# A DLRM tower on one core: 40 instead of 30 product steps by rows, 62 steps per half, couples transposed two at a time, dummies in the head's waits

### What does this kernel compute?

```python
e = jnp.stack([tbl_0[ids[:, 0]], ..., tbl_31[ids[:, 31]]], axis=1)   # 512 x 32 x 64
rows, cols = np.triu_indices(32, k=1)
p, q = e[:, rows, :], e[:, cols, :]
pij = jnp.einsum('bpe,dpe,bpd->bp', p, kernel, q)                    # 512 x 496
z = pij @ W.T + b                                                    # 512 x 256
h = jnp.concatenate([z, dense_ctx], axis=1)
h = jnp.maximum(h @ W_top1 + b_top1, 0.0)
h = jnp.maximum(h @ W_top2 + b_top2, 0.0)
y = h @ W_top3
```

### What does the change do?

18 and 22 steps of the halves go by rows (30 before, 40 now), from an earlier step on; VectorE sums 14 of them, each placed behind the next group of TensorE's selector sums. The four "diags" steps per half become two, each of eight 64x64 matmuls in place of four 64x128, so a half has 62 steps, and 84 products in all go through the selector sums (98 before). The rows' sums of a half now fill two chunks of up to 128 rows (one before). Couples are transposed and copied out in twos from couple 12 (first half) and couple 2 (second half). At the end the dense part of the first MLP layer goes ahead of the late part of z, and that layer goes over all four outputs for each half of z. Dummy matmuls stand ahead of the waits for couples 2, 3, 4 and 6 of the first half (6, 6, 4, 6), and warm-ups go from 10 to 14. The row numbers come with the ids in one load, and the ids for the look-up as one contiguous row.

```diff
-ROW_BLOCKS = (((8, 1), (9, 1), (10, 1), (12, 1), (12, 2), (13, 1), (14, 1)),
-              ((6, 0), (7, 0), (8, 1), (9, 1), (10, 0), (11, 0), (12, 0), (13, 0)))
-ROW_FROM = (17, 8)
-ROW_TO = (45, 42)
+ROW_BLOCKS = (((8, 1), (9, 1), (10, 1), (11, 1), (12, 1), (12, 2), (14, 2), (15, 1), (15, 2)),
+              ((6, 0), (7, 0), (8, 1), (9, 0), (9, 1), (10, 0), (12, 0), (12, 1), (13, 2), (14, 1), (14, 2)))
+
+ROW_FROM = (15, 4)
 ROW_SLOTS = 6
 ROW_PARTS = 4
-DVE_ROWS = 2
-
-WARM_UPS = 10
+PART_STEPS = 1.0
+
+DVE_ROWS_AT = ((0, 3, 11, 15), (0, 2, 3, 7, 10, 12, 13, 14, 20, 21))
+
+WARM_UPS = 14
+
+KEEP_BUSY = {2: 6, 3: 6, 4: 4, 6: 6}
...
-MLP_AT = (4, 8, 10, 13, 17)
+MLP_AT = (1, 9, 28, 39, 42)
...
-COUPLE_LEAD = 3
+COUPLE_LEAD = 2
+
+TWO_FROM = (12, 2)
...
-            if n % 4 >= 2:
+            if n % 4 == 2:
+
                 steps.append(("pair", n, 4 * a, at, 0))
-                at += 2
-        steps += [("singles", 4 * a + 3, 4 * a, at, 0), ("diags", 4 * a + 3, 4 * a, at + 2, 0)]
+                at += 4
+                own_four = at - 2
+            elif n % 4 == 3:
+                steps.append(("pair", n, 4 * a, own_four, 0))
+        steps.append(("singles", 4 * a + 3, 4 * a, at, 0))
+        if a % 2:
+            steps.append(("diags", 4 * a + 3, 4 * a - 4, at + 2, 0))
         at += 4
     merged, taken = [], 0
     for x, step in enumerate(steps):
         merged.append(step)
-        due = taken < len(by_rows) and x >= ROW_FROM[h] + taken * (ROW_TO[h] - ROW_FROM[h]) // len(by_rows)
-        if due and by_rows[taken][1] <= step[1]:
+        if x >= ROW_FROM[h] and taken < len(by_rows) and by_rows[taken][1] <= step[1]:
             merged.append(by_rows[taken])
             taken += 1
...
-    return h == HALVES - 1 and BY_ROWS[h].index(i) >= len(BY_ROWS[h]) - DVE_ROWS
+    return BY_ROWS[h].index(i) in DVE_ROWS_AT[h]
...
-                due(base + i + 1, "reduce", h, i, 0)
+                sums_at = [k for k in after if k > base + i and any(item[0] == "sums" for item in after[k])]
+                due(min(sums_at + [HALVES * N_STEPS - 1]), "reduce", h, i, 0)
             else:
                 for q in range(ROW_PARTS):
-                    reduced = max(reduced, base + i) + 1
-                    due(min(reduced, HALVES * N_STEPS - 1), "reduce", h, i, q)
-        rows_due = min(max(base + BY_ROWS[h][-1] + 2, reduced) + 1, HALVES * N_STEPS - 1)
...
-        at = -1
-        for c in range(LOOKED_UP if h == 0 else 0, COUPLES):
-
-            near = h == 0 and c < NEAR
+        at, c = -1, LOOKED_UP if h == 0 else 0
+        while c < COUPLES:
+
+            near, count = h == 0 and c < NEAR, 2 if c >= TWO_FROM[h] else 1
             at = max(h * N_STEPS + first_steps(h)[c] - (1 if near else COUPLE_LEAD), at)
             behind = [k for k in range(at - 2, at + 1) if any(item[0] == "sums" for item in after.get(k, []))]
-            due(at if near or not behind else behind[-1], "couple", h, c)
+            due(at if near or not behind else behind[-1], "couple", h, c, count)
+            c += count
     plan = [("lookup", 0, c) for c in range(LOOKED_UP)]
...
-    plan += end[:-1] + [("z_early", last), end[-1], ("z_late", last), ("h1", last, 0), ("h1", last, 1), ("h2", last),
-                        ("y", last)]
+    plan += end[:-1] + [("z_early", last), end[-1], ("dense", last, 0), ("dense", last, 1), ("z_late", last),
+                        ("h1", last, 0), ("h1", last, 1), ("h2", last), ("y", last)]
...
-            act.dma_start(row_of[:, :], row_numbers).then_inc(row_of_loaded, 16)
-            act.dma_start(ids_all, ids_t.unsqueeze(0).broadcast_to([P, 2 * LOOKED_UP, HB])
+            act.dma_start(ids_all.rearrange("p f b -> p (f b)"), ids_t.broadcast_to([P, 2 * LOOKED_UP * HB])
...
-            def transpose_couple(h, c):
-                u = TP_USES.index(("couple", h, c))
-                pe.wait_ge(gathered[h][c], 16 * 2 * HBT)
+            def transpose_couples(h, first, count):
+                u = COUPLE_USE[h, first]
                 if u:
 
                     pe.wait_ge(tp_taken, u)
-                for b in range(HBT):
-                    last = nc.tensor.transpose(ps[:, TP, b * P:(b + 1) * P],
-                                               emb[:, h * HBT + b, 2 * c * D:2 * (c + 1) * D], ident[:, :])
+                for _ in range(KEEP_BUSY.get(first, 0) if h == 0 else 0):
+                    nc.tensor.matmul(ps[:, TP, 0:P], ident[:, :], ident[:, :], start=True, stop=True)
+                for x in range(count):
+                    c = first + x
+                    pe.wait_ge(gathered[h][c], 16 * 2 * HBT)
+                    for b in range(HBT):
+                        last = nc.tensor.transpose(ps[:, TP, x * HB + b * P:x * HB + (b + 1) * P],
+                                                   emb[:, h * HBT + b, 2 * c * D:2 * (c + 1) * D], ident[:, :])
                 last.then_inc(transposed, 1)
...
+                elif kind == "diags":
+                    for x, couples in enumerate(groups_of(step)):
+                        for half, c in enumerate(couples):
+                            other = slice((1 - half) * D, (2 - half) * D)
+                            w_at = own_at * P + x // 2 * P + x % 2 * D
+                            last = nc.tensor.matmul(t[half * D:(half + 1) * D, x % 2, x // 2 * HB:(x // 2 + 1) * HB],
+                                                    kw[other, w_at:w_at + D], et[other, c, cols(h)],
+                                                    start=True, stop=True)
...
-                elif kind == "h1":
+                elif kind == "dense":
                     wait_slot(*item)
                     pe.wait_ge(dense_ready, 3)
                     for m in (2 * item[2], 2 * item[2] + 1):
-                        to = banks(*item)[:, m % 2, 0:HB]
-                        nc.tensor.matmul(to, dense_w[:, m * P:(m + 1) * P], dense_x[:, cols(h)], start=True, stop=False)
-                        for kk in range(ZM):
-                            pe.wait_ge(z_ready[h][kk], 1)
-                            mm = nc.tensor.matmul(to, w1_sb[:, kk, m * P:(m + 1) * P], z[:, kk, :],
+                        nc.tensor.matmul(banks(*item)[:, m % 2, 0:HB], dense_w[:, m * P:(m + 1) * P],
+                                         dense_x[:, cols(h)], start=True, stop=False)
+                elif kind == "h1":
+
+                    at_once = h == HALVES - 1
+                    for kk in (item[2:] if at_once else range(ZM)):
+                        pe.wait_ge(z_ready[h][kk], 1)
+                        for m in range(H1M) if at_once else (2 * item[2], 2 * item[2] + 1):
+                            mm = nc.tensor.matmul(banks("dense", h, m // 2)[:, m % 2, 0:HB],
+                                                  w1_sb[:, kk, m * P:(m + 1) * P], z[:, kk, :],
                                                   start=False, stop=(kk == ZM - 1))
-                        mm.then_inc(h1_summed, 1)
+                            if kk == ZM - 1:
+                                mm.then_inc(h1_summed, 1)
                 elif kind == "h2":
                     wait_slot("h2", h)
                     for kk in range(H1M):
@@ -733,6 +784,8 @@
     w = _np.concatenate([a["L0_rec_W"], _np.zeros((D1, 1), k.dtype)], axis=1)
```

More of the change, by code:

```diff
@@ L104 @@
 BY_ROWS = [[i for i, s in enumerate(steps) if s[0] == "rows"] for steps in STEPS]
-FILLS = 2
-SUM_CHUNKS = 2 * FILLS
+FILLS = [-(-len(summed) // FILL_STEPS) for summed in SUMMED]
+SUM_CHUNKS = 2 * max(FILLS)
 ROWS = [16 * len(blocks) for blocks in ROW_BLOCKS]
@@ L114, in chunks_of @@
     rows = [(SUM_CHUNKS + c, min(P, ROWS[h] - c * P)) for c in range(-(-ROWS[h] // P))]
-    return [(c, P) for c in range(SUM_CHUNKS - 2)] + rows + [(c, P) for c in range(SUM_CHUNKS - 2, SUM_CHUNKS)]
+    early = 2 * FILLS[h] - 2
+    return [(c, P) for c in range(early)] + rows + [(c, P) for c in range(early, early + 2)]
 def row_place(h, i):
@@ L147, in due @@
         after.setdefault(step, []).append(item)
-    last, reduced = HALVES - 1, 0
+    last, reduced = HALVES - 1, 0.0
     for h in range(HALVES):
@@ L186, in make_plan @@
     end = [item for step in sorted(after) if step >= HALVES * N_STEPS for item in after[step]]
-    plan += end[:-1] + [("z_early", last), end[-1], ("z_late", last), ("h1", last, 0), ("h1", last, 1), ("h2", last),
-                        ("y", last)]
+    plan += end[:-1] + [("z_early", last), end[-1], ("dense", last, 0), ("dense", last, 1), ("z_late", last),
+                        ("h1", last, 0), ("h1", last, 1), ("h2", last), ("y", last)]
     return plan
 PLAN = make_plan()
-SLOT_USES = [item for item in PLAN if item[0] in ("step", "z_early", "h1", "h2", "y")]
+SLOT_USES = [item for item in PLAN if item[0] in ("step", "z_early", "dense", "h2", "y")]
 TP_USES = [item for item in PLAN if item[0] in ("lookup", "couple", "rows_out")]
@@ L198 @@
 ACT_ROWS = [row for row in ROW_PRODUCTS if not by_dve(*row)]
```

(58 more changed lines are left out.)

32 lines of the change are left out of this document (18 added, 14 removed).

### What does the profiler show before the change?

One profiled execution on the slowest core, in us unless ns is written; L12 is line 12 of the kernel. 1 busy time (PEld: TensorE's weight loads), 2 busy tenths in 40 slices (PEclk: granted clock), 3 DMA queues, 4 the chain that ended last, 5 costly groups with the idle time before them and its releaser, 6 DMA issues.

```text
span 239.6 us, 4760 instructions
## 1 busy us (share of the span) xinstructions
PE 223.6 (93%) x1564; PEld 132.3 (55%) x1564; DVE 159.9 (67%) x148; ACT 130.5 (54%) x951; POOL 115.4 (48%) x126
## 2 busy tenths in 40 slices
PE   7497699999999999998999999999999999899896
PEld 7265445656554655464465475674556454554583
DVE  0713827767789878995976726456797789798020
ACT  2002000107794879885678547556797659995021
POOL 5777777777777777777777777500000000000000
PEclk9899979999999999999999999999999999999999
DMA  6814923134599635352625413320211220000000
GB/s 174 309 24 129 328 64 119 28 109 119 123 345 351 206 70 166 115 149 80 197 86 148 118 27 112 113 92 0 88 31 62 88 90 1 0 3 0 0 3 0
DMA packets 11001, 25.55 MB, mean 107 GB/s; under 512 B 3297, under 2 KB 3937, under 8 KB 10850
## 3 DMA queue, kind: packets, MB, share of 16 engines
q1 hardware_dynamic: 6706, 20.26, 24.3%
q0 software_dynamic: 3840, 3.94, 8.1%
q10 hardware_dynamic: 432, 1.05, 1.5%
HBM read 25.24 MB, written 0.00 MB: 105 GB/s over the span
## 4 chain that ended last, share of the span: by engine, by line
PE 82%; POOL 6%; issue 5%; DMA 4%; DVE 1%; ACT 1%; DVEq 0%
PE ps L638 36%; PE ps L653 19%; PE ps L631 12%; POOL emb L421 6%; PE ps L603 4%; PE ps L662 4%; PE ps L704 3%; DMA emb<-in_tbl,ids_sb 3%; PE ps L712 3%; DVE prod L515 1%; PE ps L720 1%; DMA ids_sb<-in_ids 1%; PE ps L701 1%; ACT et L440 0%; PE ps L614 0%
## 5 line engine op out<-in xcount | busy, mean ns | idle before, releaser
L515 DVE TENSOR_TENSOR prod<-ps,et 128x1024 f32<-128x1024 f32 x98 | 115.5, 1217 | 48.4 <-PE ps L638 46.5
L421 POOL DMA_INDIRECT emb<-in_tbl,ids_sb x120 | 114.7, 956 | 37.8 <-issue 36.3
L453 ACT ACTIVATE row_prod<-row_prod 128x64 f32<-128x64 f32 x448 | 107.1, 244 | 0.4 <-DVE row_prod L505 0.4
L638 PE MATMUL ps<-et,kw 64*128 64x256 f32 x784 | 101.4, 391 | 4.6 <-issue 2.1
L638 PEld LDWEIGHTS ps<-et,kw 64*128 64x128 f32 x784 | 74.8, 188 | 34.5 <-issue 30.4
L453 ACT ACTIVATION_READ_ACCUMULATOR row_prod<-row_prod 128x1 f32 x448 | 85.1, 190 | 0.0
L653 PE MATMUL ps<-prod,sel 128*32 128x512 f32 x392 | 48.0, 605 | 0.0
L505 DVE TENSOR_TENSOR row_prod<-ps,emb 128x1024 f32<-128x1024 f32 x30 | 36.5, 1217 | 8.5 <-PE ps L631 8.5
L440 ACT ACTIVATE et<-ps 128x256 f32<-128x256 f32 x30 | 11.5, 382 | 55.0 <-PE ps L603 55.0
L631 PE MATMUL ps<-kw,et 64*128 64x512 f32 x120 | 32.1, 611 | 0.0
L653 PEld LDWEIGHTS ps<-prod,sel 128*32 128x32 f32 x392 | 10.2, 110 | 23.8 <-issue 17.7
(11 more groups left out here) (34 smaller groups left out, 53.9 us busy)
## 6 DMA issues: line engine op xcount, KB each, us to landing
kw<-in_k_chunks SPq DMA_DIRECT2D x32, 512.0 KB, 3.4
emb<-in_tbl,ids_sb POOLq DMA_INDIRECT x120, 2.5
w_sb<-in_w_t SPq DMA_DIRECT2D x1, 1280.0 KB
w_sb<-in_w SPq DMA_DIRECT2D x2, 512.0 KB
pij<-in_ids_t ACTq DMA_DIRECT2D x1, 512.0 KB, 6.0
emb<-in_lookup_tables SPq DMA_DIRECT2D x1, 512.0 KB, 6.2
emb<-in_lookup_tables ACTq DMA_DIRECT2D x1, 512.0 KB, 8.4
w1d_raw<-in_w_dense SPq DMA_DIRECT2D x1, 256.0 KB
```

The costliest lines, as they stand in the source:

```text
L421: pool.indirect_dma_start(emb[:, bt, (2 * c + x) * D:(2 * c + x + 1) * D], None, tables[f], bass.IndirectOffsetOnAxis(ids_sb[:, f, bt:bt + ...
L453: last = nc.scalar.activation(pairs, pairs, ACT.Copy, accum_out=row_sums[:, h * HBT + STEPS[h][i][4], row:row + 1])
L515: nc.vector.tensor_tensor(prod[:, a % PROD_SLOTS, :, :].rearrange("p j (g b) -> p j g b", b=HB), t.rearrange("p j (g b) -> p j g b", b=HB) ...
L638: last = nc.tensor.matmul(t[:, jj, x * HB:(x + 1) * HB], kw[own, (own_at + x) * P:(own_at + x + 1) * P], et[own, right, cols(h)], start=Tr ...
```

### What were the times without the change?

| what | value |
|---|---|
| time, median of 3 | 239.61 us (239.11 to 239.76) |
| profiled execution: its time, its span | 241.61 us, 239.6 us |
| TensorE (PE) busy | 223.6 us (93%) |
| VectorE (DVE) busy | 159.9 us (67%) |
| ScalarE (ACT) busy | 130.5 us (54%) |
| GpSimd (POOL) busy | 115.4 us (48%) |
| mean granted TensorE clock | 0.986 |

### Faster or slower?

Run time went down by 1.1%.

| what | before | after |
|---|---|---|
| time, median | 239.69 us (239.11 to 239.76) | 236.82 us (236.01 to 237.84) |
| profiled execution: its time, its span | 241.61 us, 239.6 us | 236.42 us, 234.4 us |
| TensorE (PE) busy | 223.6 us | 221.6 us (95%) |
| VectorE, ScalarE busy | 159.9, 130.5 us | 173.3 us (74%), 122.1 us (52%) |

The ratio is 0.9888, 95% interval 0.9843 to 0.9932: faster by 2.9 us, just under half of the 5.9 us that were forecast, though inside the range of 230.5 to 237.8 us. The profiled execution of before took 2 us more than its median; the span lies 2.0 to 2.1 us under the time in every execution listed.

The account below looks back on a forecast made before the run. TensorE was taken as the bound, busy 223.6 of 239.6 us. 239.6 - 4.0 (net TensorE work) - 1.5 (end) - 0.5 (couple copies) = 233.6 us, stated as 233.8 us; range 230.5 to 237.8 us.

Parts of the forecast that it names:

- 4.0 us of net TensorE work: Selector sums, rows and z matmuls: 6.5 us of products go, 2.5 us for second chunks of row sums come.
- 1.5 us at the end: Last 8 us: dense matmuls and the first layer's new order fill about 1.5 us of TensorE's idle time.
- 0.5 us of couple copies: Between the halves: copying couples in twos may save 0.5 us of waits.
- I count the head as nothing: Start of the kernel, waiting for a gather: slow matmuls won back and dummies on the path, taken together as zero.
- The dummies: Head: 0.46 us each; those before couples 2 to 4 win back up to 1 us, six before couple 6 may cost 2.8.
- The selector sums: TensorE's sums: 14 products go at 0.46 us each, 6.5 us less.
- The second chunk of row sums: Each half: two transposes (0.36 us) and 0.9 us of z matmuls added, 2.5 us for both halves.
- a fifth of the old z matmuls: Second chunk in each half: z matmuls priced at a fifth of 4.52 us, 0.9 us.
- The 2.7 us of idle time: End of the kernel: TensorE said to idle 2.7 of the last 8 us.
- VectorE's twelve further reductions: VectorE: twelve more at 1.21 us, 14.5 us, less four products of 1.22 us; little stall expected beside TensorE's sums.
- ScalarE is relieved: ScalarE: the change was said to lighten its load; no size given.

### Why was the prediction right on the direction and wrong on the size?

The forecast was 233.8 us: 4.0 us of net TensorE work, 1.5 us at the end and 0.5 us of couple copies off a TensorE-bound kernel, with the head counted as nothing. It came to 236.82 us, from 239.69. The head is here the time up to the transposes of couple 7, the last couple that is fetched just one step ahead.

**The main cause of the gain.** Fourteen products fewer go through TensorE's selector sums, ten of them from steps moved to row sums, which ScalarE and VectorE share, and TensorE is what bounds the kernel from about 40 us on. The sums fell from 48.0 to 41.0 us of TensorE's time, and the time from the transposes of couple 7 to the end, where TensorE carries the chain, fell from 198.2 to 194.7 us, although 2.8 us of work had moved into it. Without the ten steps there is no gain: with the old rows steps and the old places of the first half's MLP put back in the changed kernel it took 242.22 us, 5.4 us more and 1.1% more than the kernel before; with the rows steps alone put back 244.03 us. Not all of that is TensorE's work. In the traced execution of the first of these two the stretch behind couple 7 was 6.8 us longer: 2.4 us of it were a wait for ScalarE's row sums, 1.3 us slow matmuls behind that wait, 0.9 us other waits and 2.1 us TensorE's work. The ten steps put into the kernel before, with nothing else, were not run.

**The step that failed: "I count the head as nothing."** The sum took the price of every product that went, wherever it stood, and set nothing against it for what the change adds to the head, the merged load and the dummies. What left the head came back behind couple 7: a diags step and a group of sums, 2.8 us of work. The diags step (0.95 us) had stood ahead of a wait for a gather (1.8 us in the trace of before), where a step less saves nothing. The group of sums (1.85 us) had stood behind that wait, on the chain, and its leaving does shorten the head: with the merged load and no dummies in both, couple 7 followed couple 4 by 13.64 us with the new steps and by 15.72 us with the old ones. In the change as it was made, the merged load and the dummies took this back. Where neither kernel has dummies and both have the merged load, the new steps, with all else that changed, gain 241.68 - 236.27 = 5.4 us, near the 5.9 us forecast; the kernel before without the merged load is 2.2 us faster than with it, and that the sum had at nothing.

What this did to the head as a whole is an estimate, as no execution of the kernel before near its median was traced: in the two traced executions couple 7 stood at 41.44 us before and 39.67 us after, but the first of them took 241.61 us. If the stretch behind couple 7 is as long in the median executions as in the traced ones, with spans 2.0 us under the times, couple 7 stood at 239.69 - 2.0 - 198.2 = 39.5 us before and 236.82 - 2.0 - 194.7 = 40.1 us after, 0.6 us later. Then 3.5 us gained behind couple 7, less 0.6 us ahead of it, make the 2.9 us measured.

**What kept the head from getting shorter.** The ids of all gathers landed 3.2 us later, since the 4 KB load of row numbers that had stood first on ScalarE's queue was gone and the 512 KB of look-up ids started at once beside the ids (5.20 us instead of 1.99). With a spare 4 KB load put first on that queue again the ids landed in 2.0 us. The prediction didn't see this at all; its sum has no term for the merged load. Put into the kernel before alone, it cost 2.2 us (241.68 against 239.52 us). In the changed kernel it can't be told apart from the dummies by undoing one thing: with the row numbers apart 236.35 us, without dummies 236.27 us, both within noise of 236.82 us. The traces show why. With late ids couple 7 still waits for its gather behind the dummies; with early ids no gather is waited for, the look-up ends 2.5 us later, and each dummy delays a couple. With both undone one execution transposed couple 7 at 37.15 instead of 39.67 us and took 233.97 us, near the forecast; the median was 235.21 us, since two of four executions took 236.5 us. How the missing 3.0 us divide between the merged load, the dummies and the sizes below stays open.

**Two loads side by side.** In the trace of before the ids started 0.4 us ahead of the 512 KB load and took 2.0 us; after, both started at 0.74 us and the ids took 5.2 us. The Trainium skill, "DMA: Bandwidth & Descriptors", section "Queues, rings and completion order", says that each DMA engine takes turns between the queues for which it has work. The traces agree as far as they go: ids beside the other load took longer; the turns themselves no trace shows.

**The dummies.** Forecast: up to 1 us won back from slow matmuls, with the six before couple 6 perhaps on the path. In the profiled execution after, the granted clock is 1.00 in every 6 us of the head, where before it was 0.80, 0.91 and 0.72 in three of them, and the dummies cost 0.27 us each (6.0 us for 22), not 0.46. They don't hold the clock by themselves: with the same dummies and the row numbers apart it was 0.80 and 0.91 again between 6 and 18 us. And the times of the kernel before don't follow its clock: executions with a mean clock of 1.0 took 239.24 to 239.56 us, those with 0.985 or 0.986 between 239.14 and 240.05 us, but for two of 241.61 and 241.80 us; two more of 241.8 us had 0.993 and 0.979. So there was little to win, perhaps because waits for gathers swallow the difference; the kernel before with dummies alone was not run.

**Sizes.** The selector sums: 7.0 us less, 6.5 forecast; 0.55 of the 7.0 is one group that ran slowly in the trace of before. The second chunk of row sums: z matmuls 9.4 to 12.5 us and transposes 0.9 to 1.3 us, 3.5 us where 2.5 us were forecast. The sum took a fifth of the old z matmuls, 0.9 us, for the four more of a half. In the chain the first half's z matmuls took 4.52 us for 20 before and 6.17 us for 24 after, 1.65 us for four with 16 rows, so a chunk of few rows cost nearly twice a full one. One by one they are no shorter either (z matmuls of the kernel after, by shape: count | busy us, mean ns | idle us):

```profile
L707 PE MATMUL ps<-pij,w_sb 128*128 128x256 f32 x40 | 10.2, 394 | 0.1
L707 PE MATMUL ps<-pij,w_sb 48*128 48x256 f32 x4 | 1.4, 428 | 0.0
L707 PE MATMUL ps<-pij,w_sb 16*128 16x256 f32 x4 | 1.4, 426 | 0.0
```

For the weight loads "TensorE: Matmul & The Clock Gate", section "LDWEIGHTS (loading the stationary operand)" of the Trainium skill, states that the time goes by columns and not by rows; here 182 ns for 16 rows and 189 ns for 128, both with 128 columns, agree.

The end: from the start of the last group of selector sums to the end of the y copy it took 238.0 - 224.9 = 13.1 us before and 232.8 - 220.4 = 12.3 us after, 0.8 us less where 1.5 us were forecast. The dense matmuls do fill the wait for ScalarE's copy, but the first layer's matmuls then run back to back and the waits behind them stay. The 2.7 us of idle time that the forecast saw in the last 8 us came from a window that ran 0.4 us past the end; up to the end TensorE idled 2.3 us, before and after alike.

By these rows 6.3 us of work and waits went from the stretch behind couple 7 (3.5 us of time and the 2.8 us that moved in), and the sum said 6.0 us. That they are so near is in part luck: the second chunks cost 1.0 us more and the end gave 0.7 us less than forecast, and shorter waits (behind couple 7 TensorE idled 5.1 us instead of 6.1) and the rest made up for it.

**VectorE and ScalarE.** VectorE's twelve further reductions stalled nothing that shows: it was busy 173.3 of 234.4 us, and TensorE waits for it 0.2 us at the contractions. "ScalarE is relieved" was too weak a word: with the old rows steps back, and 28 of their sums on ScalarE instead of 26, TensorE waited for ScalarE's sums near the end, 4.9 us with the first half's MLP at its late places and 2.4 us with it at its old ones.

### What carries over to other kernels?

Price removed work by where it stands: work ahead of a wait for a transfer saves nothing when it goes, work behind the last such wait saves its full price, and work that slips from the one side to the other costs its full price. Set a price, too, against each thing that a change adds to the start of a kernel. Merging a small load into a larger one also changes what starts next on the queue it leaves; look at what the next transfer will then run beside.

### What did the runs show of the hardware?

What stood first on the other queue mattered more here than the size of the load: with a 4 KB load first on ScalarE's queue, 68 KB of ids landed in 2.0 us; with 512 KB first there, in 5.2 us. The early landing had a price on the other side: with the row numbers apart the look-up's matmuls ended at 18.3 instead of 15.8 us, in part at a lower granted clock.

From couple 7 to the end five runs of the changed kernel's steps took 194.7 to 194.8 us, whatever their heads did. The times of one kernel's executions went with the mean granted clock in some cases and not in others: with the small load first 235.65 us had 1.0 and 238.75 us 0.986, but without the dummies 235.67 us had 0.985 and 236.87 us 0.993.

A wait of TensorE near the end cost more than its own length: behind 4.9 us of waiting for ScalarE's row sums the granted clock was 0.50 for the next 4 us, the lower of the two levels, and behind 2.4 us it was 0.57. Sixteen sums took 3.57 and 3.17 us there instead of 1.85 us.
